# A Perceiver layer on one core: rounding steps of a weight quantiser on GpSimd, its other steps at fixed places, a layer norm in two parts, and finer waits around the queries

## The chip, the core and the metric

The kernel runs on one core of a Trainium2 chip, in one launch. The metric is device time in microseconds (us). The engines are named as the profile names them: PE (TensorE), DVE (VectorE), ACT (ScalarE), POOL (GpSimd) and SP (SyncE, which here only issues DMAs).

## The reference

```python
x = x + cross_attention(layernorm(x), ctx)     # 512 queries, 8192 keys, 16 heads of 32, then an MLP
x = x + local_attention(layernorm(x))          # window 256, rotary positions
x = x + fp4_ffn(layernorm(x))                  # weights and activations quantised to FP4 in blocks of 16
...
q = (x @ Wq + bq);  k = (y @ Wk + bk);  v = (y @ Wv + bv)
...
scale = max(max(abs(xb)) / 6.0, 1e-12)         # one for each block of 16
q = GRID[searchsorted(MID, abs(xb / scale))] * sign(xb) * scale   # GRID = 0 .5 1 1.5 2 3 4 6
```

`x` is 512x512, `ctx` is 8192x384. The FFN's three weights are 1408x512 each.

## The kernel before

The program is a row of stages. The change is in the first, "project" (0 to 342.8 us of the span): it turns `ctx` into keys and values and writes them to DRAM, computes the queries from `layernorm(x)`, takes the maxima of a part of the first head's scores, and beside all this quantises the FFN's weights for the last stage. A stage ends with a barrier of all five engines: nothing of "attend" starts before every engine has done its part of "project".

**PE and its readers.** `ctx` goes by in 16 blocks of 512 rows, two blocks a pass (`two_blocks(i)`, blocks 2i and 2i+1, u = 0 and 1). Of a block PE does `keys` (4 groups g of 9 matmuls into two PSUM banks `k_ps`), `next_y` (12 transposes of the next block into `yT_ps`) and `values` (4 tiles t of 9 matmuls into two banks `v_ps`). ACT reads `k_ps` twice (`kf` in float32, `k_hi` in float16), `yT_ps` once (`yT_hi`) and `v_ps` (into `v`). DVE forms the low halves: `key_low` (`kf - k_hi`, both in SBUF) and `y_low` (`yT_ps - yT_hi`). PE's `maxima` computes, from block 2 on, four tiles of scores into the three banks of `yT_ps` and a fourth, once in a block (`VALUES_1`, after values tile t = 1) and in blocks 3, 8 and 10 a second time (`VALUES_3`, after t = 3); DVE reduces each to its maximum, ACT exponentiates the fourth. So these tiles wait for `y_low` to have read `yT_ps`, and `next_y` for their reductions. The last pass does `keys` of both blocks before most of the values and has tiles at `KEYS_2` and `VALUES_2` too.

**The quantiser.** 24 units (i, w): 8 slices of 3 weights, 128x704 each. The steps of a unit: `scales` on DVE (block maxima, scale, its reciprocal), POOL's multiplication (`qn`), `rounder` on DVE (two operations on `qn`, giving `qr`), `add` and `subtract` of `qr` on DVE (`qs`, `grid`: the sum rounds), POOL's multiplication by the scale (`w_whole`), `halves` on DVE (`w_out`, two operations). DVE takes one step from the list `STEPS` behind each of the first three `key_low` of a block, and the others after `y_low`:

```python
STEPS += [(scales, w)] + ([(halves, w - 1)] if w else []) + [(rounder, w), (add, w), (subtract, w)]
...
key_low(i, u, g)
if g < 3:
    quantize(1)
maxima(b - 1, VALUES_3, range(2 * g, min(2 * g + 2, TT)))
```

**The queries.** In block 0 DVE takes the layer norm of `x` (`layer_norm_vector`: statistics, a variance, then, with ACT's square root `sd`, the normalised `xn_q`); ACT's square root (`layer_norm_scalar`) stands between its keys and its `yT_hi` of block 0. After block 1 PE transposes `xn_q` (16 transposes through `v_ps`), ACT copies the four parts out (`xnT_q`), PE does 16 float32 matmuls into `k_ps`, ACT writes `qf` and `q_hi`, DVE `q_lo`; then block 2 begins.

**The order.** Each engine's instructions stand in the order in which they are written; the engines are joined by semaphores. SP stores keys and values and loads `ctx` and weight slices in an order of its own, which the change leaves.

Of the kernel before, what the change touches and what calls it, by code (L numbers as in the profile page):

```python
# [22 lines left out]
ALU = mybir.AluOpType  # L23
ACT = mybir.ActivationFunctionType
AX = mybir.AxisListType
# [5 lines left out]
P = 128  # L31
# [103 lines left out]
def perceiver(nc, a, out):  # L135

    with ExitStack() as whole:
# [121 lines left out]
        def layer_norm_vector(dve, chain, var_ready, sd_ready, k, xn, xn_ready, first=0, tiles=range(TT)):  # L259

# [7 lines left out]
            nc.vector.tensor_scalar(ve[:], mv[:, :, 1], EPS, None, ALU.add).then_inc(var_ready, 1)  # L268
            dve.wait_ge(sd_ready, k)
# [6 lines left out]
            for t in tiles:  # L276
                nc.vector.tensor_scalar(xn[:, t, :], x[:, t, :], mv[:, t, 0:1], r2[:, t:t + 1],  # L277
                                        ALU.subtract, ALU.mult).then_inc(xn_ready, 1)

# [16 lines left out]
        with ExitStack() as st:  # L296
# [16 lines left out]
            qscale = sb("qscale", [P, UB])  # L313
# [45 lines left out]
            q_done = sem("q_done")  # L359
# [137 lines left out]
            def _(pool):  # L497
# [3 lines left out]
                def unit(i, w):  # L501
# [3 lines left out]
                    wait(pool, q_done, 3 * i + w)  # L505
# [5 lines left out]
                    wait(pool, q_done, 3 * i + w + 1)  # L511
                    wait(pool, halved, 3 * i + w)
                    nc.gpsimd.tensor_tensor(w_whole[:].rearrange("p (b e) -> p b e", e=QB),  # L513
                                            grid[:].rearrange("p (b e) -> p b e", e=QB),
                                            qscale[:].unsqueeze(2).to_broadcast([P, UB, QB]),
# [5 lines left out]
                pool.wait_ge(wq_ready, 3)  # L521
# [9 lines left out]
            def _(act):  # L531
# [88 lines left out]
            def _(dve):  # L620
# [23 lines left out]
                def scales(i, w):  # L644
# [5 lines left out]
                    wait(dve, wq_ready, 3 * i + w)  # L650
                    chain.link(nc.vector.tensor_scalar(qscale[:], amax[:], 1.0 / 6.0, 1e-12, ALU.mult, ALU.max))
                    chain.link(nc.vector.reciprocal(qinv[:], qscale[:]))
                    nc.vector.tensor_scalar(qinv[:], qinv[:], BELOW, None, ALU.mult).then_inc(qinv_ready, 1)

                def rounder(i, w):

                    wait(dve, qn_ready, 3 * i + w + 1)
                    chain.link(nc.vector.tensor_scalar(qr[:].bitcast(U32), qn[:].bitcast(U32), EXPONENT, None,
                                                       ALU.bitwise_and))
                    chain.link(nc.vector.tensor_scalar(qr[:], qr[:], 1.0, ROUND, ALU.max, ALU.mult))  # L660

                def add(i, w):
                    chain.link(nc.vector.tensor_tensor(qs[:], qn[:], qr[:], ALU.add))

                def subtract(i, w):
                    wait(dve, wq_ready, 3 * i + w)
                    nc.vector.tensor_tensor(grid[:], qs[:], qr[:], ALU.subtract).then_inc(q_done, 1)  # L667

                def halves(i, w):

                    wait(dve, wq_ready, 3 * i + w + 1)
# [1737 lines left out]
```

## Time and profile before

| | |
|---|---|
| median of 3 runs | 1344.97 us (1344.9 to 1345.64) |
| the profiled execution's own time | 1344.25 us |
| its span, first to last instruction | 1342.5 us |
| PE busy | 1293.7 us, 96% |
| DVE, ACT, POOL busy | 1097.2, 975.0, 711.2 us |
| mean granted clock of PE | 0.996 of full |

The span is the time on the core; the 1.75 us between it and the execution's time lie around it. A busy PE in this profile is one with a matmul under way; matmuls overlap, so one of 0.38 us is followed by the next 0.215 us later.

### The profile page before, as it was taken

What the parts mean: (1) busy time and instruction counts of PE and PEld (TensorE: products, weight loads), DVE (VectorE), ACT (ScalarE), POOL (GpSimd) and SP (SyncE); (2) the same over time, 40 slices, a digit from 0 to 9 for tenths busy, and PEclk for the clock granted to TensorE, in tenths of its full rate; (3) what the DMA queues carried; (4) which work ended last, traced back from release to release, by engine and by line L of the source; (5) the groups of instructions that cost most, each with busy time, mean ns of one, the idle gap of its engine ahead of it and who ended that gap; (6) DMA issues with size and microseconds to landing.
All of it is one profiled execution on the core that took longest, in us unless ns stands there. A gap on an engine that the chain in (4) does not pass through costs nothing. (4 is left out here: it accounts for less than half of the span.)

```text
span 1342.5 us, 39357 instructions
## 1 busy us (share of the span) xinstructions
PE 1293.7 (96%) x16386; PEld 668.1 (50%) x16386; DVE 1097.2 (82%) x1819; ACT 975.0 (73%) x2002; POOL 711.2 (53%) x336
## 2 busy tenths in 40 slices
PE   6999999998999999999999999999999999999998
PEld 4444444444445554555555555555554445576454
DVE  5768888888798888888898888888886755588885
ACT  4454555454899999999999999999999832354332
POOL 0311221222689888988898898889887001111121
PEclk9999999999999999999999999999999999999999
DMA  7667877776533222122212212221210030690000
GB/s 261 195 169 194 220 228 221 200 220 176 164 129 94 70 69 71 39 71 69 62 49 70 69 31 69 69 71 40 71 58 31 4 149 2 139 202 16 1 9 24
DMA packets 127798, 137.49 MB, mean 102 GB/s; under 512 B 44995, under 2 KB 108995, under 8 KB 125699
## 3 DMA queue, kind: packets, MB, share of 16 engines
q1 hardware_dynamic: 127622, 134.98, 35.7%
q8 instruction: 130, 2.13, 0.7%
q14 instruction: 46, 0.38, 0.1%
HBM read 75.70 MB, written 44.17 MB: 89 GB/s over the span
## 5 line engine op out<-in xcount | busy, mean ns | idle before, releaser
L1381 DVE TENSOR_REDUCE early<-attend_banks 128x1 f32<-128x512 f32 x952 | 589.6, 681 | 65.4 <-PE attend_banks L1081 63.9
L1539 POOL TENSOR_TENSOR early<-early,attend_prob 128x1152 f32<-128x1152 f32 x210 | 557.0, 2652 | 42.5 <-ACT attend_prob L1338 22.3
L1338 ACT ACTIVATE attend_prob<-attend_banks 128x512 f32<-128x512 f32 x1024 | 555.9, 601 | 17.6 <-PE attend_banks L1121 9.8
L1121 PE MATMUL attend_banks<-early,k_first 97*32 97x512 f16 x2560 | 267.1, 382 | 2.9 <-ACT attend_prob L1338 1.6
L1081 PE MATMUL attend_banks<-k_first,early 96*32 96x512 f16 x2272 | 213.8, 382 | 0.7
L1121 PE MATMUL attend_banks<-early,attend_k_rest 97*32 97x512 f16 x1536 | 160.7, 380 | 1.1 <-ACT attend_prob L1338 0.9
L1294 ACT ACTIVATE attend_banks<-attend_banks,early 128x512 f32<-128x512 f32 x238 | 160.2, 673 | 0.0
L1081 PE MATMUL attend_banks<-attend_k_rest,early 96*32 96x512 f16 x1536 | 141.7, 380 | 0.0
L1134 PE MATMUL attend_banks<-attend_prob,wkv_area 128*32 128x512 f32 x1024 | 135.8, 592 | 0.0
L1134 PE MATMUL attend_banks<-attend_prob,attend_vh_odd 128*32 128x512 f32 x1024 | 135.3, 592 | 0.0
L1081 PEld LDWEIGHTS attend_banks<-k_first,early 96*32 96x32 f16 x2272 | 74.2, 95 | 101.4 <-DVE early L1381 75.7
L513 POOL TENSOR_TENSOR project_w_whole<-project_grid,project_qscale 128x704 f32<-128x704 f32 x24 | 33.3, 1387 | 172.1 <-DVE project_grid L667 172.1
L1121 PEld LDWEIGHTS attend_banks<-early,k_first 97*32 97x32 f16 x2560 | 83.6, 96 | 48.6 <-ACT attend_prob L1338 36.4
L567 ACT ACTIVATE project_v<-project_v_ps 128x512 f32<-128x512 f32 x64 | 38.1, 597 | 83.9 <-PE project_v_ps L806 83.9
L1145 PE MATMUL attend_banks<-attend_prob,ones 128*32 128x96 f32 x2208 | 95.7, 245 | 0.0
L1145 PEld LDWEIGHTS attend_banks<-attend_prob,ones 128*32 128x32 f32 x2208 | 74.8, 110 | 36.0 <-issue 1.2
L507 POOL TENSOR_TENSOR project_qn<-early,project_qinv 128x704 f32<-128x704 f32 x24 | 38.0, 1584 | 87.7 <-issue 50.2
L549 ACT ACTIVATE early<-project_k_ps,project_bk 128x512 f32<-128x512 f32 x64 | 44.0, 687 | 54.0 <-PE project_k_ps L787 52.1
L1081 PEld LDWEIGHTS attend_banks<-attend_k_rest,early 96*32 96x32 f16 x1536 | 48.4, 95 | 67.4 <-DVE early L1381 50.9
L804 PE MATMUL project_v_ps<-project_w_hi,project_yT_hi 128*128 128x512 f16 x192 | 73.5, 383 | 5.6 <-ACT project_v L567 5.6
L787 PE MATMUL project_k_ps<-project_yT_hi,project_w_hi 128*128 128x512 f16 x192 | 72.5, 379 | 2.3 <-ACT project_q_hi L603 1.4
L805 PE MATMUL project_v_ps<-project_w_lo,project_yT_hi 128*128 128x512 f16 x192 | 73.3, 382 | 0.0
(230 smaller groups left out, 1977.9 us busy)
## 6 DMA issues: line engine op xcount, KB each, us to landing
v_scratch<-project_v SPq DMA_DIRECT2D x16, 1024.0 KB, 8.9
early<-in_ctx_dram SPq DMA_DIRECT2D x16, 768.0 KB, 6.3
k_first<-k_scratch SPq DMA_DIRECT2D x36, 256.0 KB, 3.4
k_scratch<-project_k_hi SPq DMA_DIRECT2D x64, 128.0 KB, 3.0
k_scratch<-project_k_lo SPq DMA_DIRECT2D x64, 128.0 KB, 3.2
attend_vh_odd<-v_scratch SPq DMA_DIRECT2D x8, 1024.0 KB, 5.2
wkv_area<-v_scratch SPq DMA_DIRECT2D x7, 1024.0 KB, 5.1
attend_k_rest<-k_scratch SPq DMA_DIRECT2D x24, 256.0 KB, 3.4
```

What stands on the lines that cost most here:

```text
L549: nc.scalar.activation(kf[:, g % 2], k_ps[:, g % 2], ACT.Identity, bias=bk[:, g:g + 1], scale=1.0 / WSCALE).then_inc(kf_ready, 1)
L787: last = nc.tensor.matmul(k_ps[:, g % 2], (w_lo if p == 2 else w_hi)[:, 0, k, cols], (yT_lo if p == 1 else yT_hi)[:, u, k], start=(k, p) = ...
L804: nc.tensor.matmul(v_ps[:, t % 2], yT_hi[:, u, k, cols], w_hi[:, 1, k], start=k == 0, stop=False)
L805: nc.tensor.matmul(v_ps[:, t % 2], yT_hi[:, u, k, cols], w_lo[:, 1, k], start=False, stop=False)
L1081: last = nc.tensor.matmul(pre_ps[c * HD:(c + 1) * HD, bank, :], q_stack[0:KROWS, h, queries], keys_at(s, part * BLK, (part + 1) * BLK)[0:K ...
L1121: last = nc.tensor.matmul(s_ps[c * HD:(c + 1) * HD, s_bank(h, n), :], key_rows[:, c * HD:(c + 1) * HD], q_stack[0:KROWS + 1, h, :], start= ...
L1134: last = nc.tensor.matmul(pv_ps[t * HD:(t + 1) * HD, :], vh[s][:, BT * q + t, :], prob[:, q % PSLOTS, t, :], start=q == 0, stop=q == QUADS ...
L1145: last = nc.tensor.matmul(den_ps[t * HD:(t + 1) * HD, 0:P - HD], ones[:], of_block(prob[:, q % PSLOTS, n, 0:ADDED], t), start=q == 0 and n ...
L1294: nc.scalar.activation(pre_ps[:, bank], pre_ps[:, bank], ACT.Exp, bias=tile_low[:, s, SUM_J, part:part + 1], accum_out=part_sum[:, s, part ...
L1338: nc.scalar.activation(prob[:, q % PSLOTS, t, :], s_ps[:, s_bank(h, BT * q + t)], ACT.Exp).then_inc(p_ready, 1)
L1381: nc.vector.tensor_reduce(tile_low[:, s, j, part:part + 1], pre_ps[:, bank], AX.X, ALU.max, negate=True).then_inc(pre_read, 1)
L1539: nc.gpsimd.tensor_tensor(sums, sums, prob[:, q % PSLOTS, 0:POOL_TILES, 0:ADDED], ALU.add).then_inc(pool_summed, 1)
```

## The change

`add` and `subtract` leave DVE: POOL does them between its two multiplications, each waiting for the one before through `wq_ready`, which now counts three for a unit. `qscale` has two buffers. The list `STEPS` goes: DVE's steps stand at written places, none of them between the last `key_low` of a block and `y_low` (but in the last pass a `rounder` before the last `key_low`), and in a block whose `key_low` share DVE with `VALUES_3` tiles ("crowded") none among the `key_low` at all. The layer norm is cut: its statistics come after block 0's `y_low`, its rest after block 1's keys; ACT's square root after block 0's values. PE waits for each part of the transposed `x`, for each of its copies, and for each bank of queries, where it waited for all of them. The last maximum over tiles (`take_head_max`) stands before the last `halves`.

```diff
                     wait(pool, qinv_ready, 3 * i + w + 1)
-                    wait(pool, q_done, 3 * i + w)
...
-                    wait(pool, q_done, 3 * i + w + 1)
-                    wait(pool, halved, 3 * i + w)
+                    n = 3 * i + w
+                    pool.wait_ge(qr_ready, n + 1)
+                    nc.gpsimd.tensor_tensor(qs[:], qn[:], qr[:], ALU.add).then_inc(wq_ready, 1)
+                    pool.wait_ge(wq_ready, 3 * n + 1)
+                    nc.gpsimd.tensor_tensor(grid[:], qs[:], qr[:], ALU.subtract).then_inc(wq_ready, 1)
+                    pool.wait_ge(wq_ready, 3 * n + 2)
+                    wait(pool, halved, n)
...
                     for u in range(2):
                         keys_out(i, u)
+                        y_high(i, u)
+                        values_out(i, u)
                         if i == 0 and u == 0:
                             layer_norm_scalar(act, var_ready, sd_ready, 1)
-                        y_high(i, u)
-                        values_out(i, u)
...
                 def rounder(i, w):
-                    wait(dve, qn_ready, 3 * i + w + 1)
+                    n = 3 * i + w
+                    wait(dve, qn_ready, n + 1)
+                    wait(dve, wq_ready, 3 * n - 1)
...
-                def add(i, w):
-                    chain.link(nc.vector.tensor_tensor(qs[:], qn[:], qr[:], ALU.add))
-                def subtract(i, w):
-                    wait(dve, wq_ready, 3 * i + w)
-                    nc.vector.tensor_tensor(grid[:], qs[:], qr[:], ALU.subtract).then_inc(q_done, 1)
...
+                    def keys(u, behind):
                         b = 2 * i + u
                         for g in range(G):
                             key_low(i, u, g)
-                            if g < 3:
-                                quantize(1)
                             maxima(b - 1, VALUES_3, range(2 * g, min(2 * g + 2, TT)))
+                            for step, unit, w in behind.get(g, ()):
+                                step(unit, w)
                         maxima(b, KEYS_2)
...
+                    first = [(scales, i, 0)], [(halves, i - 1, 2)] if i else []
+                    if last:
+                        keys(0, {0: first[0], 1: first[1]})
+                        y_low(i, 0)
+                        rounder(i, 0)
+                        maxima(2 * i, VALUES_1)
+                        keys(1, {0: [(scales, i, 1)], 1: [(halves, i, 0)], 2: [(rounder, i, 1)]})
+                        scales(i, 2)
+                        halves(i, 1)
+                        rounder(i, 2)
+                        maxima(2 * i + 1, VALUES_2)
+                        take_head_max()
+                        halves(i, 2)
+                        return
+                    crowded = (2 * i - 1, VALUES_3) in part_at
+                    keys(0, {} if crowded else {0: first[0], 1: first[1]})
+                    y_low(i, 0)
+                    for step, unit, w in (first[0] + first[1] if crowded else []):
+                        step(unit, w)
+                    rounder(i, 0)
+                    maxima(2 * i, VALUES_1)
+                    if i == 0:
+                        dve.wait_ge(x_in, 16)
+                        layer_norm_stats(chain, var_ready)
+                    scales(i, 1)
+                    halves(i, 0)
+                    rounder(i, 1)
+                    crowded = (2 * i, VALUES_3) in part_at
+                    keys(1, {} if crowded else {1: [(scales, i, 2)]})
+                    if i == 0:
+                        layer_norm_rest(dve, chain, var_ready, sd_ready, 1, xn_q, xn_ready)
...
+                    y_low(i, 1)
+                    if crowded:
+                        scales(i, 2)
+                    halves(i, 1)
+                    rounder(i, 2)
+                    maxima(2 * i + 1, VALUES_1)
...
                         wait(pe, khi_ready, n - 1 if g >= 2 else (2 * i + u) * G)
+                        if (i, u) == (1, 0) and g < 2:
+                            pe.wait_ge(qhi_ready, G - 1 + g)
...
-                pe.wait_ge(vs_ready, 2 * BT)
                 pe.wait_ge(khi_ready, 2 * G)
                 for k in range(DK):
-                    if k >= 2:
+                    if k < 2:
+                        pe.wait_ge(vs_ready, 2 * BT - 1 + k)
+                    else:
                         pe.wait_ge(turned_out, k - 1)
...
-                pe.wait_ge(turned_out, DK)
...
                     for k in range(DK):
+                        if g == 0:
+                            pe.wait_ge(turned_out, k + 1)
...
-                pe.wait_ge(qhi_ready, G)
```

On ACT in block 0, behind the last `k_hi` of its keys, there stood before:

```order
L551 ACTIVATE project_k_hi<-project_k_ps,project_bk 128x512
L282 ACT_TABLE_LOAD
L282 ACTIVATE sd<-ve 128x4
L560 ACTIVATE project_yT_hi<-project_yT_ps 128x1536
L567 ACTIVATE project_v<-project_v_ps 128x16x32 x4
```

and now:

```order
L562 ACTIVATE project_k_hi<-project_k_ps,project_bk 128x512
L571 ACTIVATE project_yT_hi<-project_yT_ps 128x1536
L578 ACTIVATE project_v<-project_v_ps 128x16x32 x4
L289 ACT_TABLE_LOAD
L289 ACTIVATE sd<-ve 128x4
```

The square root and its table load moved behind the block's `yT_hi` and four copies of values.

On DVE in block 2 (i = 1, u = 0), from the second `key_low` (`project_k_lo`) on, there stood before:

```order
L638 TENSOR_TENSOR project_k_lo<-early,project_k_hi 128x512
L658 TENSOR_SCALAR project_qr<-project_qn 128x704
L660 TENSOR_SCALAR project_qr<-project_qr 128x704
L638 TENSOR_TENSOR project_k_lo<-early,project_k_hi 128x512
L663 TENSOR_TENSOR project_qs<-project_qn,project_qr 128x704
L638 TENSOR_TENSOR project_k_lo<-early,project_k_hi 128x512
L642 TENSOR_TENSOR project_yT_lo<-project_yT_ps,project_yT_hi 128x1536
L667 TENSOR_TENSOR project_grid<-project_qs,project_qr 128x704
```

and now:

```order
L649 TENSOR_TENSOR project_k_lo<-early,project_k_hi 128x512
L681 TENSOR_SCALAR project_w_out<-project_w_whole 128x704
L682 SCALAR_TENSOR_TENSOR project_w_out<-project_w_whole,project_w_out 128x704
L649 TENSOR_TENSOR project_k_lo<-early,project_k_hi 128x512 x2
L653 TENSOR_TENSOR project_yT_lo<-project_yT_ps,project_yT_hi 128x1536
L673 TENSOR_SCALAR project_qr<-project_qn 128x704
L675 TENSOR_SCALAR project_qr<-project_qr 128x704
```

The rounding (`qr`) moved behind `y_low` (`yT_lo`), the sum and the difference left the engine, and the halves of the unit before (`w_out`) came forward.

On POOL a unit was two instructions and is four; the first unit now:

```order
L513 TENSOR_TENSOR project_qn<-early,project_qinv 128x704
L519 TENSOR_TENSOR project_qs<-project_qn,project_qr 128x704
L521 TENSOR_TENSOR project_grid<-project_qs,project_qr 128x704
L524 TENSOR_TENSOR project_w_whole<-project_grid,project_qscale 128x704
L513 TENSOR_TENSOR project_qn<-early,project_qinv 128x704
```

The second and third rows are new on this engine, ahead of the multiplication that `halves` waits for.

## Rows read from the trace of the kernel before

**Rows 1.** Stretches: length; PE, PEld, DVE, ACT, POOL busy (x count); clock, DMA share, GB/s.
```profile
0.00:71.50 71.50, 57.97 (x254) 30.30 (x255) 45.09 (x66) 31.79 (x44) 14.26 (x12) 0.98 0.67 214
71.50:322.30 250.80, 240.71 (x1179) 115.89 (x1180) 210.65 (x330) 130.14 (x206) 57.91 (x39) 1.00 0.75 210
342.80:1120.00 777.20, 772.47 (x13081) 394.09 (x13082) 664.04 (x1095) 722.98 (x1585) 600.33 (x243) 1.00 0.22 68
```

**Rows 2.** Timeline of PE in block 0: start, duration, line, operands, count, [idle before].
```profile
24.58 0.38 PE L806 MATMUL project_v_ps<-project_w_hi,project_yT_lo 128*128 128x512 f16 x1
29.88 0.61 PE L804 MATMUL project_v_ps<-project_w_hi,project_yT_hi 128*128 128x512 f16 x1 [4.91 <-ACT project_v L567]
```

**Rows 3.** Stretches just after that gap; the clock is third from last.
```profile
29.80:33.00 3.20, 3.12 (x8) 1.15 (x9) 3.20 (x6) 0.51 (x2) 0.00 (x0) 0.52 1.06 227
33.00:36.00 3.00, 3.00 (x16) 1.37 (x14) 2.15 (x6) 1.15 (x2) 1.39 (x1) 1.00 0.85 292
```

**Rows 4.** Timeline of ACT in block 0.
```profile
27.79 0.20 ACT L282 ACTIVATE sd<-ve 128x4 f32<-128x4 f32 x1 [5.00 <-DVE ve L268]
27.90 1.43 ACT L560 ACTIVATE project_yT_hi<-project_yT_ps 128x1536 f16<-128x1536 f32 x1
```

**Rows 5.** Timeline of PE around the queries.
```profile
51.88 0.38 PE L806 MATMUL project_v_ps<-project_w_hi,project_yT_lo 128*128 128x512 f16 x1
53.00 1.06 PE L833 MATMUL project_v_ps<-ident,late 128*128 128x128 f32 x8 [0.73 <-issue]
...
56.14 14.00 PE L841 MATMUL project_k_ps<-late 128*128 128x512 f32 x32 [0.69 <-ACT late L594]
71.50 0.39 PE L787 MATMUL project_k_ps<-project_yT_hi,project_w_hi 128*128 128x512 f16 x1 [1.36 <-ACT project_q_hi L603]
```

**Rows 6.** Waits of PE, 71.5 to 323 us: total, times, longest.
```profile
PE project_yT_ps L767 <- issue: 4.4, 5, 0.9
PE project_yT_ps L743 <- issue: 2.9, 3, 1.9
PE project_yT_ps L767 <- DVE early L682: 1.5, 2, 0.8
```

**Rows 7.** Timeline of ACT, DVE and PE in block 6.
```profile
155.72 1.45 ACT L560 ACTIVATE project_yT_hi<-project_yT_ps 128x1536 f16<-128x1536 f32 x1
...
158.60 1.75 DVE L642 TENSOR_TENSOR project_yT_lo<-project_yT_ps,project_yT_hi 128x1536 f16<-128x1536 f32 x1
...
160.45 0.81 PE L767 MATMUL project_yT_ps<-k_first,early 96*128 96x512 f16 x3 [0.88 <-issue]
```

**Rows 8.** Groups of instructions by line, 0 to 460 us: busy, mean ns, idle before.
```profile
L1539 POOL TENSOR_TENSOR early<-early,attend_prob 128x1152 f32<-128x1152 f32 x35 | 92.7, 2649 | 6.6 <-ACT attend_prob L1338 3.3
L638 DVE TENSOR_TENSOR project_k_lo<-early,project_k_hi 128x512 f16<-128x512 f32 x64 | 49.5, 773 | 15.5 <-ACT project_k_hi L551 14.9
L513 POOL TENSOR_TENSOR project_w_whole<-project_grid,project_qscale 128x704 f32<-128x704 f32 x24 | 33.3, 1387 | 172.1 <-DVE project_grid L667 172.1
L667 DVE TENSOR_TENSOR project_grid<-project_qs,project_qr 128x704 f32<-128x704 f32 x24 | 21.2, 885 | 0.3
L663 DVE TENSOR_TENSOR project_qs<-project_qn,project_qr 128x704 f32<-128x704 f32 x24 | 21.2, 884 | 0.1
```

**Rows 9.** Timeline of POOL and DVE in block 7.
```profile
172.25 1.39 POOL L513 TENSOR_TENSOR project_w_whole<-project_grid,project_qscale 128x704 f32<-128x704 f32 x1 [7.15 <-DVE project_grid L667]
172.59 1.60 DVE L638 TENSOR_TENSOR project_k_lo<-early,project_k_hi 128x512 f16<-128x512 f32 x1 [0.42 <-ACT project_k_hi L551]
```

**Rows 10.** Timeline of DVE and PE at the stage's end.
```profile
323.87 0.69 DVE L638 TENSOR_TENSOR project_k_lo<-early,project_k_hi 128x512 f16<-128x512 f32 x1 [1.27 <-ACT project_k_hi L551]
334.38 0.82 PE L767 MATMUL project_yT_ps<-k_first,early 96*128 96x512 f16 x3 [1.37 <-DMA k_scratch<-project_k_lo]
...
338.34 1.88 DVE L682 TENSOR_REDUCE early<-project_yT_ps 128x1 f32<-128x512 f32 x3
...
342.81 0.40 PE L1121 MATMUL attend_banks<-early,k_first 97*32 97x512 f16 x4 [1.30 <-PEq L296]
```

More of the change, by code:

```diff
@@ L257, in load_keys, with layer_norm_stats @@
             sp.dma_start(dst[2 * HD:3 * HD], k_dram[h, 0:HD, keys]).then_inc(k_in[s][c], 16)
-        def layer_norm_vector(dve, chain, var_ready, sd_ready, k, xn, xn_ready, first=0, tiles=range(TT)):
+        def layer_norm_stats(chain, var_ready, first=0):
             for t in range(first, TT):
@@ L268, in layer_norm_vector, with layer_norm_rest @@
             nc.vector.tensor_scalar(ve[:], mv[:, :, 1], EPS, None, ALU.add).then_inc(var_ready, 1)
+        def layer_norm_rest(dve, chain, var_ready, sd_ready, k, xn, xn_ready, tiles=range(TT)):
             dve.wait_ge(sd_ready, k)
@@ L278, in layer_norm_vector @@
                                         ALU.subtract, ALU.mult).then_inc(xn_ready, 1)
+        def layer_norm_vector(dve, chain, var_ready, sd_ready, k, xn, xn_ready, first=0, tiles=range(TT)):
+            layer_norm_stats(chain, var_ready, first)
+            layer_norm_rest(dve, chain, var_ready, sd_ready, k, xn, xn_ready, tiles)
         def layer_norm_scalar(act, var_ready, sd_ready, k):
@@ L358, in perceiver @@
             qn_ready = sem("qn_ready")
-            q_done = sem("q_done")
+            qr_ready = sem("qr_ready")
             wq_ready = sem("wq_ready")
@@ L520, in _ @@
                     unit(0, w)
-                pool.wait_ge(wq_ready, 3)
+                pool.wait_ge(wq_ready, 9)
                 pool.wait_ge(b2_in, 16)
@@ L683, in maxima, with take_head_max @@
                                                     negate=True).then_inc(pre_read, 1)
-                STEPS = []
-                for w in range(3):
-                    STEPS += [(scales, w)] + ([(halves, w - 1)] if w else []) + [(rounder, w), (add, w), (subtract, w)]
-                STEPS.append((halves, 2))
+                def take_head_max():
+                    dve.wait_ge(pre_read, EARLY_TILES)
+                    nc.vector.tensor_reduce(neg_max[:, 0], tile_low[:, 0], AX.X, ALU.min).then_inc(max_ready, 1)
                 def two_blocks(i, last):
-                    steps = iter(STEPS)
-                    def quantize(count):
-                        for _ in range(count):
-                            part, w = next(steps)
-                            part(i, w)
-                    def keys(u):
+                    def keys(u, behind):
                         b = 2 * i + u
@@ L724, in two_blocks @@
-                    assert next(steps, None) is None
+                    first = [(scales, i, 0)], [(halves, i - 1, 2)] if i else []
[12 more added lines that the diff above has]
+                        return
```

37 lines of the change are left out of this document (11 added, 26 removed).

## The prediction

> **What bounds the kernel now.** I read the stretches first [rows 1]: in attention PE is busy 772 of 777 us and ACT 723, and the change does not touch it, so 777 us and what follows stay. "Project" is also PE's: in the steady passes (blocks 2 to 15, 71.5 to 322.3 us) it is busy 240.7 of 250.8 us. DVE is busy 210.7 there, POOL 57.9. So taking work from DVE is worth at most what PE waits for DVE. The reader is to see three places where PE waits: 10.1 us spread over the steady passes (250.8 - 240.7), and, among the 13.5 us before block 2 (71.50 - 57.97), one long gap in block 0 and a string of small ones around the queries. A fourth is the stage's end, where the barrier adds up what is late. The gaps then come from the timeline of PE and its waits, and for each I ask what the engine that ended it was doing.
>
> **Block 0: the layer norm.** PE starts a matmul of the values at 24.58 and the next at 29.88 [rows 2], 5.30 us where 0.215 is usual: 5.1 lost. It waited for ACT to empty a bank. ACT had been idle for 5.00 us, waiting for DVE's variance, before a square root of 0.20 us, and only then came `yT_hi`, 1.43 us [rows 4], and the copies that free the banks. After the gap the granted clock is at 0.52, the lower of the two levels: 8 matmuls in 3.2 us, where at the upper level 16 take 3.0 [rows 3]. Eight at the upper level need 1.7 with the last one's tail, so 1.5 more is lost. Sum 6.6. Now ACT goes on from 22.8 at the latest (27.79 - 5.00) with `yT_hi` to 24.2 and one copy of 512 columns (under 0.7, as 1536 take 1.43) to 24.9, and the table load no longer stands ahead of them; the wait of PE at 24.8 is gone or 0.1. Next in line is `y_low`, which DVE now does ahead of the statistics; PE wants it 18 matmuls later (28.7), and DVE, free of the layer norm, has it by about 25 to 26. The variance is then ready before ACT has copied the last values, so the square root delays block 1's `kf` by its own 0.2. **-6.6**; if the second half of the layer norm, now after block 1's keys and behind POOL's longer units, were late for the transposes, up to 1 of it would come back.
>
> **The queries.** From the last matmul of block 1's values (51.88) to block 2's first (71.50) are 19.6 us [rows 5]; 16 transposes and the 14.0 us of query matmuls are needed. First wait: the transposes start at 53.00, for ACT's last copy of values; the new first four use the other bank, free already. The last transposes then end at about 54.7 (ACT's copy of tile 0 and a transpose group follow each other, 0.6 and 0.45 us by estimate from 1.06 for eight records) and the matmuls begin there, not at 56.14, as each waits for its own part: 1.4. Last wait: block 2 started 1.36 us idle behind the last `q_hi`; now its first bank waits for the third `q_hi`, written 3.5 us earlier (14.0 / 4): 1.4 to 1.5. **-3.0**, bounds 2 to 3.3. DVE's `q_lo`, SP's twelve loads of `q_stack` behind it, and the first score tiles then stand about 1.4 us later relative to block 2; if that were late, the stall is at most that 1.4.
>
> **The steady passes.** PE's waits there [rows 6] fall into sorts:
> - Five at score tiles, 4.4 in all, that the profile gives to "issue". Block 6 shows one [rows 7]: `yT_hi` ends at 157.17, `y_low` starts at 158.60 and ends at 160.35, the tiles start at 160.45 after 0.88 idle. DVE spent the 1.4 us in between on the quantiser's sum and two `key_low`, put off by `rounder`. All five are in the first block of a pass. In the new order nothing stands between the last two `key_low` and `y_low`: it can start at 157.2 and end at 158.95, 0.6 before PE asks (160.45 - 0.88 = 159.57). **-4.4.**
> - Three at transposes, 2.9: the first 1.9 in the pass with block 3's second tiles, two of about 0.5 in the passes of blocks 8 and 10. DVE interleaved the reductions with quantising steps; the new order keeps these out of crowded blocks. **-2.6.**
> - Two at second tiles, 1.5, released by DVE's reductions, which stood behind `subtract` and `scales`, and this behind POOL. Now `rounder` alone, two operations, stands there. **-1.5.**
> - The rest, 1.2 or so, I leave: transfers.
>
> So 8.5 can go. DVE gets 24 x (0.885 + 0.884) = 42.4 us less in the whole stage [rows 8]. POOL gets two operations more for each of 24 units. Their price isn't in the trace: the multiplications of 128x704, whose second input is one value for 16, take 1.39; 1152 columns with two full inputs take 2.65 [rows 8], so 1.62 by columns. I take 1.6 (two full inputs), bounds 1.39 and 2.65. POOL's chain from `rounder` to `w_whole` is then 2 x 1.6 + 1.39 = 4.6 us and a unit 6.0; 18 of a pass of about 36 us (250.8 us are seven, the last one short), so POOL is no bound, and each unit's chain (4.6, the next `qn` 1.4, `rounder` about 1.1, so 7.1 by estimate) fits three times.
>
> What comes back is that POOL works longer beside DVE. While POOL's multiplication ran from 172.25 to 173.64, a `key_low` begun at 172.59 took 1.60 us, to 0.55 behind POOL's end, where it usually takes 0.69 [rows 9]: held. The mean of `key_low` is 0.773 [rows 8], 5 us in 64. With POOL busy twice as long, and `scales` of the third unit put between the second and third `key_low` of a pass's second block, there the last `key_low` may find POOL at `qn`: 1.4 late, and with 0.6 of slack `y_low` 0.8 late for PE. I count this once or twice in the six passes before the last, 1.0 in all. **Steady sum -7.5**, bounds -3.7 (held in all six, 0.8 each) and -8.8.
>
> Against this change speaks a rule of the Trainium skill, Perfetto Trace Analysis, section Optimizing Scalar/DVE Operations: GpSimd and VectorE share a read port, so moving operations between them might not help. The held `key_low` agrees with it; `y_low` and the reductions are not seen held in this trace, and they are most of what PE waits for. By the rule the steady term would be 0 and the sum 10.6; by the rows it is 18.1.
>
> **The stage's end.** The last `key_low` is at 323.87; SP's stores of those keys have to land before the last tiles, which start at 334.38, 1.37 idle [rows 10]. DVE reads them only from 338.34, 3.0 behind PE's last one, as the quantiser's steps stand before; then the head's maximum, a row of matmuls, the barrier, attention at 342.81. In the new order scales, two halves and a rounder come before, done by about 334 by my count (after the reductions of `KEYS_2` tiles at 327), so the reductions follow the tiles and end near 337.3; PE's ten warming transposes end at 339.6, so the row starts 1.5 earlier. Against it: `rounder` in front of the last `key_low` may delay the stores by up to 1.0. And the last unit's POOL chain (4.6), `halves` and its store now stand at the end, done at about 341, just where the barrier would be. **-1.1**, bounds +1 and -1.6.
>
> **Sum.** 6.6 + 3.0 + 7.5 + 1.1 = 18.2. The profiled execution (1344.25, span 1342.5) would go to 1326.05; it lies 0.72 under the median of 1344.97, so the median goes to **1326.8 us**.
>
> **Rivals.**
> 1. *DVE gains no time where it matters* (POOL holds it as the rule above has it): block 0, queries and end stay, 6.6 + 3.0 + 1.0 = 10.6; 1334.4 us. For: `key_low` held now, twice the POOL time. Against: `y_low` and reductions aren't. 0.22.
> 2. *More goes than I count*: no new hold, 8.8 steady, 3.3, 1.6, and the low clock at the start of attention, if PE comes to it without so long a gap (about 1.5 of 3.4 us): 6.6 + 3.3 + 8.8 + 1.6 + 1.5 = 21.8; 1323.2 us. 0.18.
> 3. *Slower*: POOL's chain becomes the wait of every block. If the sum and difference take 2.65 each (a chain of 6.7 and a unit of 8.1) and DVE, waiting in order at `halves` and `rounder`, comes to `key_low` late, ACT cannot write `kf` (two buffers) and PE waits for `k_ps`. From 0.8 us a block over 13 blocks on it eats 10.6; at 1.5 us a block it gives -10.6 + 19.5 = +8.9, 1353.9 us. For: `key_low` stands behind three waits on POOL in a pass's second block. Against: a unit has 12 us, a third of a pass. 0.07.
> 4. *It only moves the block 0 gap*: PE then waits for the late `xn_q` and at the stage's end for the last halves, and POOL holds DVE: about 1344 us. 0.05.
> My forecast: 0.48.
>
> **How the numbers follow.** The likeliest alone spans 1325 to 1333 (1.3 and 0.5 less, 3.8 and 2.1 more, by the bounds of the steady passes and the end). The range to hold 8 in 10 takes in rival 2 with the least of its terms and rival 1 with the end's loss (1334.4 + 2): 1320 to 1337. A change under 0.2% (2.7 us) is about what a measurement cannot tell from none here. Faster: 0.48 + 0.22 + 0.18 = 0.88; same 0.05; slower 0.07.
>
> **What would show it.** In the profile of after: no gap near 25 us and no clock of 0.5 there; block 2's keys at about 61.9 instead of 71.50; POOL's two new groups at about 1.6 us; no PE waits at score tiles in first blocks, a few of up to 1 us in second blocks; attention starting about 18 us earlier, at 324.6, and as long as before. I am wrong if `key_low` comes to a mean over 1.1 us or if DVE's idle time behind POOL stands ahead of it, if PE's waits for `y_low` only change blocks, or if the barrier is ended by DVE or SP.

## The result, and the profile after

| | before | after |
|---|---|---|
| median | 1345.31 us (1344.9 to 1346.67, 4 runs) | 1333.75 us (1331.46 to 1335.99, 4 runs) |
| ratio | | 0.9914, 95% interval 0.9900 to 0.9929 |
| span of the profiled execution | 1342.5 us | 1333.1 us |
| first matmul of attention | 342.81 us | 334.68 us |

The change makes the kernel faster by 11.6 us (0.7 to 1.0%). The forecast was 1326.8: the sign and the range hold, 7 us of the 18.2 did not come. The two profiled executions are 9.4 us apart, not 11.6 (that of the changed kernel is the second longest of its four), so the rows below add up to 9.4. The time is within 0.7 us of what the first rival gives (1334.4), so two questions remain: which 7 us, and whether that rival's reason is the right one.

First the stretches of the changed kernel: block 0, block 1 with the queries, all from block 2 to the attention, and of this blocks 4 and 5, and the last pass with the stage's end (length; busy time of PE, PEld, DVE, ACT, POOL; clock, DMA share, GB/s).

```profile
12.55:29.82 17.27, 17.02 (x84) 8.29 (x85) 14.80 (x23) 9.53 (x13) 4.84 (x3) 1.00 0.82 283
29.82:63.09 33.27, 32.82 (x133) 16.03 (x132) 26.09 (x35) 16.73 (x26) 19.80 (x11) 1.00 0.71 207
63.09:334.68 271.59, 258.30 (x1261) 125.60 (x1260) 229.91 (x313) 137.82 (x221) 139.40 (x84) 0.98 0.74 207
...
100.78:144.02 43.24, 38.03 (x178) 18.01 (x177) 34.59 (x46) 18.40 (x30) 21.12 (x14) 0.92 0.69 191
...
290.88:334.68 43.80, 39.57 (x193) 19.31 (x192) 32.53 (x48) 20.31 (x35) 21.96 (x14) 0.96 0.67 193
```

The kernel before, over the stretch from block 2 to the attention, and block 0 and block 1 with the queries:

```profile
11.41:35.25 23.84, 18.67 (x85) 8.58 (x85) 18.87 (x37) 10.70 (x15) 3.05 (x2) 0.93 0.80 260
35.25:71.50 36.25, 33.22 (x133) 15.99 (x132) 24.36 (x28) 16.74 (x26) 10.88 (x5) 1.00 0.55 166
71.50:342.81 271.31, 256.32 (x1260) 123.89 (x1261) 225.60 (x353) 137.14 (x219) 62.23 (x42) 1.00 0.75 208
```

The reader is to see three things. Block 0 goes from 23.84 to 17.27 and the queries' stretch from 36.25 to 33.27, as forecast. From block 2 on nothing is gained: 271.31 before, 271.59 after. And there DVE, with 40 instructions fewer, is busy *longer*, 229.91 instead of 225.60. The pass of blocks 4 and 5, at 43.24, is the worst (37.57 before).

What PE waits for in that stretch (total, times, longest), to be put beside [rows 6]:

```profile
PE project_yT_ps L787 <- issue: 7.7, 3, 5.2
PE project_yT_ps L787 <- DMA k_scratch<-project_k_lo: 2.3, 1, 2.3
PE project_yT_ps L787 <- DMA k_first<-project_k_hi: 1.1, 1, 1.1
```

All that [rows 6] shows is gone: the five score-tile waits in first blocks, the three at transposes, the two at second tiles. In their place stand three others at score tiles, all in second blocks (5, 7 and 13), 7.7 us in sum.

DVE's and POOL's groups in the changed kernel show where DVE's time went:

```profile
L649 DVE TENSOR_TENSOR project_k_lo<-early,project_k_hi 128x512 f16<-128x512 f32 x64 | 60.6, 962 | 28.3 <-ACT project_k_hi L562 28.0
L682 DVE SCALAR_TENSOR_TENSOR project_w_out<-project_w_whole,project_w_out 128x704 f16<-128x704 f32 x24 | 33.1, 1380 | 0.8
L681 DVE TENSOR_SCALAR project_w_out<-project_w_whole 128x704 f16<-128x704 f32 x24 | 20.8, 867 | 0.4 <-POOL project_w_whole L524 0.4
L666 DVE TENSOR_SCALAR project_qinv<-project_qinv 128x44 f32<-128x44 f32 x24 | 13.7, 572 | 0.8
L664 DVE TENSOR_SCALAR project_qscale<-project_amax 128x44 f32<-128x44 f32 x24 | 8.6, 360 | 0.8
L519 POOL TENSOR_TENSOR project_qs<-project_qn,project_qr 128x704 f32<-128x704 f32 x24 | 43.3, 1804 | 88.2 <-DVE project_qr L675 88.2
L521 POOL TENSOR_TENSOR project_grid<-project_qs,project_qr 128x704 f32<-128x704 f32 x24 | 42.5, 1772 | 1.9
```

and the same groups before (`key_low` is in [rows 8], 49.5):

```profile
L674 DVE SCALAR_TENSOR_TENSOR project_w_out<-project_w_whole,project_w_out 128x704 f16<-128x704 f32 x24 | 27.7, 1156 | 0.8
L658 DVE TENSOR_SCALAR project_qr<-project_qn 128x704 uint32<-128x704 uint32 x24 | 12.5, 521 | 9.0 <-POOL project_qn L507 9.0
L673 DVE TENSOR_SCALAR project_w_out<-project_w_whole 128x704 f16<-128x704 f32 x24 | 12.5, 520 | 12.0 <-POOL project_w_whole L513 12.0
L651 DVE TENSOR_SCALAR project_qscale<-project_amax 128x44 f32<-128x44 f32 x24 | 4.5, 187 | 7.5 <-POOL project_w_whole L513 7.0
```

`key_low` is longer by 11.1 us, the halves by 5.4 and 8.3, `qscale` by 4.1, `qinv` by 9.2 (4.5 before, like `qscale`): 38.1 us, while instructions of 42.4 left. Where they are longer because POOL runs beside them, I call them held.

Last, the worst place, DVE, POOL and PE in blocks 4 and 5 (start, duration, line, operands, [idle before]):

```profile
111.54 1.76 DVE L653 TENSOR_TENSOR project_yT_lo<-project_yT_ps,project_yT_hi 128x1536 f16<-128x1536 f32 x1 [0.73 <-ACT project_yT_hi L571]
...
122.46 0.97 DVE L666 TENSOR_SCALAR project_qinv<-project_qinv 128x44 f32<-128x44 f32 x1
...
126.86 2.77 DVE L649 TENSOR_TENSOR project_k_lo<-early,project_k_hi 128x512 f16<-128x512 f32 x2
...
132.59 2.47 DVE L649 TENSOR_TENSOR project_k_lo<-early,project_k_hi 128x512 f16<-128x512 f32 x2
134.98 1.75 DVE L653 TENSOR_TENSOR project_yT_lo<-project_yT_ps,project_yT_hi 128x1536 f16<-128x1536 f32 x1
...
122.00 1.39 POOL L524 TENSOR_TENSOR project_w_whole<-project_grid,project_qscale 128x704 f32<-128x704 f32 x1
...
127.64 0.69 ACT L560 ACTIVATE early<-project_k_ps,project_bk 128x512 f32<-128x512 f32 x1 [3.79 <-DVE project_k_lo L649]
...
136.83 1.44 PE L787 MATMUL project_yT_ps<-k_first,early 96*128 96x512 f16 x3 [5.21 <-issue]
```

Block 4 is crowded, so all its quantising steps stand between `y_low` (111.54) and block 5's first `key_low` (126.86). ACT has waited 3.79 for that `key_low`, and everything behind it is late. Between block 5's second and third `key_low` stand the third unit's scales, another 3.0 us (129.6 to 132.6). So `y_low` is late for both reasons, and PE, which needs `y_low` before the score tiles, stops for 5.21. Then it runs at the lower level of its clock (0.52 from 136.8 to 142.0). One held instruction is seen whole: `qinv`, 44 columns, usually 0.19, starts at 122.46 and ends at 123.43, 0.04 behind POOL's multiplication.

### The profile page after: what moved, and what is told of

It is laid out like the page before. It is cut to its first block and busy times, and to the rows that moved or that the text cites. A ratio compares the mean times of both kernels' runs of the same rounds, so it can differ in the third digit from the quotient of the medians.

```text
span 1333.1 us, 39363 instructions
## 1 busy us (share of the span) xinstructions
PE 1294.7 (97%) x16386; PEld 676.7 (51%) x16386; DVE 1099.3 (82%) x1771; ACT 973.5 (73%) x2002; POOL 798.7 (60%) x384
## 5 line engine op out<-in xcount | busy, mean ns | idle before, releaser
L578 ACT ACTIVATE project_v<-project_v_ps 128x512 f32<-128x512 f32 x64 | 38.1, 598 | 90.1 <-PE project_v_ps L829 89.9
L519 POOL TENSOR_TENSOR project_qs<-project_qn,project_qr 128x704 f32<-128x704 f32 x24 | 43.3, 1804 | 88.2 <-DVE project_qr L675 88.2
L649 DVE TENSOR_TENSOR project_k_lo<-early,project_k_hi 128x512 f16<-128x512 f32 x64 | 60.6, 962 | 28.3 <-ACT project_k_hi L562 28.0
```

Of the source, the lines that this page charges most:

```text
L649: nc.vector.tensor_tensor(k_lo[:, u, g], kf[:, g % 2], k_hi[:, u, g], ALU.subtract).then_inc(klo_ready, 1)
```

## The experiments

Two theories. **Theory 1 (hold):** POOL's two new operations hold DVE's instructions, so DVE gains no time, and that is the missing 7 us. **Theory 2 (placement):** it is the new places of DVE's steps, whatever they last. All times are medians, each against the kernel before in the same session (1344.8 to 1346.0). A difference under 2 us between two runs cannot be told from none: the intervals reach 1.2 to 1.5 thousandths to each side.

| run | us | ratio to before, 95% |
|---|---|---|
| e1_start_alone | 1335.93 | 0.9936 (0.9922 to 0.9951) |
| e2_scales_behind | 1333.34 | 0.9912 (0.9899 to 0.9926) |
| e3_sum_on_dve | 1348.58 | 1.0018 (1.0006 to 1.0031) |
| e4_idle_pool | 1378.43 | 1.0249 (1.0235 to 1.0263) |
| e5_two_passes | 1323.06 | 0.9836 (0.9823 to 0.9850) |
| e6_end_too | 1323.18 | 0.9837 (0.9824 to 0.9851) |
| e7_no_sum | 1326.67 | 0.9859 (0.9845 to 0.9873) |
| e8_pass_2 | 1326.37 | 0.9861 (0.9847 to 0.9874) |
| e9_order_dve | 1333.94 | 0.9922 (0.9908 to 0.9935) |
| e10_order_no_sum | 1321.14 | 0.9825 (0.9812 to 0.9839) |

The expectations give DVE's busy time as the sum of the instructions' own durations (243.9 for the changed kernel); the rows of the stretches leave overlaps out (229.91). Differences come out nearly alike (20.8 and 19.3 us between e3 and the changed kernel).

**e1: the start alone.** The kernel before, with the layer norm, ACT's order and PE's waits of the change.

```diff
+if i == 0 and u == 1:
+    layer_norm_rest(dve, chain, var_ready, sd_ready, 1, xn_q, xn_ready)
 y_low(i, u)
+if i == 0 and u == 0:
+    layer_norm_stats(chain, var_ready)
...
-pe.wait_ge(turned_out, DK)
+if g == 0:
+    pe.wait_ge(turned_out, k + 1)
```

> The kernel before, with only the layer norm's two halves moved, the ACT order of block 0 and the finer waits around the queries; the quantiser is as before. Both theories: block 0 keeps its 6.6 us and the queries their 3.0, so 1335.7 us (1334 to 1337.5), 9.6 under the kernel before. If so, the quantiser's part of the change (16 of the 18.2 us were not all its own: 8.6 of them) brings about 2 us, not 8.6. If this run lies near 1338 or above, the start alone brings less than read and the quantiser's part is worth more than 2.

1335.93, as expected. The quantiser's whole part of the change brings some 2 us (1335.93 to 1333.75, or 1.5 if each is taken against its own session) where 8.6 were forecast. From block 2 to the attention e1 is like the kernel before (271.31):

```profile
62.77:334.00 271.23, 256.32 (x1261) 123.94 (x1260) 225.60 (x353) 138.29 (x221) 62.18 (x42) 1.00 0.75 208
```

**e3 and e7: the sum on DVE again, and nowhere.** Both keep the change's places; in e3 the two operations stand directly behind each `rounder`, and the waits count accordingly.

```diff
-nc.gpsimd.tensor_tensor(qs[:], qn[:], qr[:], ALU.add)...
-nc.gpsimd.tensor_tensor(grid[:], qs[:], qr[:], ALU.subtract)...
+chain.link(nc.vector.tensor_tensor(qs[:], qn[:], qr[:], ALU.add))          # e3 alone
+nc.vector.tensor_tensor(grid[:], qs[:], qr[:], ALU.subtract)...            # e3 alone
```

> The changed kernel with its places and waits, but the rounding's addition and subtraction on DVE again. Theory 1: the lengthened instructions fall back, key part near 0.80 us mean (0.96 in the changed kernel), halves' second near 1.16, qinv near 0.2, so DVE's busy time stays within 5 us of the changed kernel although it has 42 us more instructions; the time is within 3 us of the changed kernel. Theory 2 (the move is worth its 42 us, only the places cost): DVE's busy time rises by about 40 us and the time by 5 to 15 us.

> The changed kernel without the rounding's addition and subtraction on any engine (POOL's last multiplication reads the first one's product: the weights stay unrounded, the rest as it was). The run with both on DVE has 264.7 us of DVE's busy time from block 2 to the attention, 37.2 of it in these 42 instructions, the changed kernel 243.9. Theory 1 (POOL's two hold DVE's other instructions): DVE's busy time falls to about 227.5, 16.4 below the changed kernel, and the time by 7 to 11 us, to 1323 to 1327. Theory 2 (no hold by these two): DVE's busy time stays at 240 or above and the time within 3 us of the changed kernel's 1333.8.

The stretch from block 2 to the attention, first e3, then e7:

```profile
64.44:343.92 279.48, 257.81 (x1261) 125.36 (x1260) 249.19 (x355) 137.00 (x221) 65.70 (x42) 0.99 0.72 200
```

```profile
62.01:324.99 262.98, 256.81 (x1262) 125.69 (x1260) 211.21 (x313) 137.83 (x221) 63.95 (x42) 0.99 0.76 213
```

DVE's busy time is 249.2 with the sum on DVE, 229.9 on POOL, 211.2 nowhere. So of the 38.0 us that the two operations take of DVE in this stretch, POOL's doing them gives back 18.7 as hold, and 19.3 stay gained. Neither theory's figure for DVE in e3 came: "within 5" and "about 40", measured 19.3. The first theory's "within 3 us" fell too: moving the sum is worth 14.8 us there. Its other half, that POOL's two operations hold DVE, came as forecast (e7: 18.7 less DVE time, 7.1 us less time).

And e3 is 12.7 us *slower* than e1, with the same instructions on the same engines. So with the sum on DVE the new places cost 12.7 us, and in the new places the move pays 14.8: what the quantiser's part brought, some 2 us, is their difference. Two limits: no run has the sum on POOL in the places of before, so what the move alone is worth there stays open. And of the 12.7 and 14.8 the traces show 8.3 (279.48 against 271.23) and 7.9 (against 271.59) in this stretch. Of the rest of the 14.8, some lies at the start of the attention, whose first 12 us hold 124 matmuls in e3 (clock 0.87) and 184 in the changed kernel (1.00); why e3 enters it so was not followed. Groups of DVE in e3, to be put beside those of before:

```profile
L645 DVE TENSOR_TENSOR project_k_lo<-early,project_k_hi 128x512 f16<-128x512 f32 x64 | 54.5, 873 | 17.2 <-ACT project_k_hi L558 17.1
L680 DVE SCALAR_TENSOR_TENSOR project_w_out<-project_w_whole,project_w_out 128x704 f16<-128x704 f32 x24 | 33.1, 1380 | 0.8
L679 DVE TENSOR_SCALAR project_w_out<-project_w_whole 128x704 f16<-128x704 f32 x24 | 20.8, 866 | 0.0
L668 DVE TENSOR_SCALAR project_qr<-project_qn 128x704 uint32<-128x704 uint32 x24 | 12.4, 517 | 0.0
```

Before, DVE stood idle 9.0, 12.0 and 7.5 us for POOL's products. In the new places it no longer waits (0.0), but works on something else beside POOL's multiplications and is held by them: 8.3 and 5.4 on the halves, 5.0 on `key_low`. Where 28.5 us of idle time stood, 18.7 us of hold stand. So of the 38.1 us by which instructions are longer in the changed kernel about half comes with the places, and the other half (`qscale`, `qinv`, 6.1 of `key_low`) with POOL's two operations.

**e4: two idle operations on POOL.** The kernel before, with two operations behind each unit's last multiplication, whose results nobody uses.

```diff
+for more in range(2):
+    pool.wait_ge(wq_ready, 3 * (3 * i + w) + more + 1)
+    nc.gpsimd.tensor_tensor(qs[:], grid[:], grid[:], ALU.add).then_inc(wq_ready, 1)
```

> The kernel before, with two more operations of 128x704 float32 on POOL behind each unit's last multiplication, whose results nobody reads (the next unit's addition waits for them, 10 us later). Theory 1: key parts, the second of the halves and the small scalar operations of the scales lengthen by 15 to 40 us in all, and key tiles stall more: plus 2 to plus 6 us. Theory 2: nothing on the path waits for POOL's two more, so within 1 us, and DVE's durations as before.

32.4 us slower than before. The groups:

```profile
L654 DVE TENSOR_SCALAR project_qscale<-project_amax 128x44 f32<-128x44 f32 x24 | 19.7, 821 | 9.0 <-POOL project_w_whole L513 8.6
L656 DVE TENSOR_SCALAR project_qinv<-project_qinv 128x44 f32<-128x44 f32 x24 | 16.5, 689 | 0.8
L641 DVE TENSOR_TENSOR project_k_lo<-early,project_k_hi 128x512 f16<-128x512 f32 x64 | 53.1, 829 | 13.9 <-ACT project_k_hi L554 12.8
L677 DVE SCALAR_TENSOR_TENSOR project_w_out<-project_w_whole,project_w_out 128x704 f16<-128x704 f32 x24 | 31.8, 1327 | 0.8
L667 DVE TENSOR_TENSOR project_qs<-project_qn,project_qr 128x704 f32<-128x704 f32 x24 | 21.2, 884 | 0.1
```

and what PE waits for at score tiles, to be put beside the 4.4, 5, 0.9 of [rows 6]:

```profile
PE project_yT_ps L770 <- issue: 21.3, 10, 3.1
```

`qscale` is 15.2 us longer than before, `qinv` 12.0, `key_low` 3.6, the halves' second 4.1: 34.9 in all. The addition that waits for the idle operations shows 0.1 idle, and DVE's waits for POOL's products are those of before (9.0 and 12.0 us; 8.6 instead of 7.0 ahead of `qscale`), so hardly anything waits for them; they hold. The kind of effect is theory 1's, the size more than five times what I gave it: in the order of before, DVE's steps stand among the `key_low` and ahead of `y_low`. ACT waits 15.9 us for `key_low` instead of 1.9, PE 21.3 at score tiles instead of 4.4, and the clock over the stretch from block 2 on is 0.96 instead of 1.00. The time grows about as much as DVE is held.

**e2, e8 and e5: the places.** e2 puts the third unit's scales behind `y_low` in all second blocks; e8 takes the changed kernel and moves the steps of blocks 4 and 5 alone; e5 is both, and in block 3 the maxima of the first tiles ahead of the halves.

```diff
-keys(1, {} if crowded else {1: [(scales, i, 2)]})           # e2, e5
+keys(1, {})
 y_low(i, 1)
+scales(i, 2)
...
+if spread: scales(i, 0)                                     # e8, e5: spread is true for blocks 4 and 5
 keys(0, {} if crowded else {0: first[0], 1: first[1]})
 y_low(i, 0)
-for step, unit, w in (first[0] + first[1] if crowded else []):
-    step(unit, w)
+if spread: halves(i - 1, 2)
 rounder(i, 0)
 maxima(2 * i, VALUES_1)
 scales(i, 1)
-halves(i, 0)
-rounder(i, 1)
+if not spread: halves(i, 0); rounder(i, 1)
+keys(1, {0: [(halves, i, 0)], 2: [(rounder, i, 1)]} if spread else ...)
```

> The changed kernel, with the third unit's scales behind the transposes' split in every second block instead of between two key parts. Theory 1 (POOL holds DVE's two-input operations): the three stalls at key tiles near 94, 175 and 285 us shrink only by what the scales' own 1.9 us put ahead of the key parts, and as they are 1.25 to 1.6 each they go: minus 3 to minus 4.5 against the changed kernel, and held time on DVE stays near 55 us. Theory 2 (placement, not the hold): the same minus 4, but the held time plays no part. The run tells whether these stalls come from the scales at all: if they stay, both are wrong there.

> The changed kernel with the steps of blocks 4 and 5 alone placed otherwise: the first scales ahead of block 4's key parts, the first halves behind block 5's first key part, the second rounder behind its third, the third scales behind the split. The changed kernel takes 43.24 us for this pass, 5.7 more than before, with one stall of 5.2 us and the half clock behind it. If the order of the steps is the cause: 35.5 to 37.5 us, minus 6 to 7.5, so 1326 to 1328. If the held key parts alone are: above 40 us, and 1331 or more.

> The third unit's scales behind the split in every second block (as the run before, with 1333.3 us), and in addition the two passes that still stall there: in block 3 the maxima of the first score tiles ahead of the halves and the rounder; for block 4 the first scales ahead of its key parts, and the halves and rounder of block 5 between its key parts instead of ahead of them. That run took 39.99 and 40.92 us for these passes, against 36.30 and 35.43 of passes with as many score tiles and no stall. If the order of DVE's steps makes these stalls: 36.3 to 37 and 35.4 to 37, the time 1324 to 1327. If DVE is simply full there (36.8 us of work held and all in a pass of 35.4), the second stays above 37 and the time above 1328.

Both theories expected 3 to 4.5 us of e2, and its time is no better (1333.34). In its trace the expected part is there: the stretch from block 2 to the attention is 266.90 instead of 271.59, but what follows takes 2.2 us longer (1000.6 and 998.4). Its stretch, in this blocks 4 and 5, and PE's waits:

```profile
63.40:330.30 266.90, 255.50 (x1262) 125.47 (x1260) 230.36 (x313) 138.00 (x221) 142.31 (x84) 0.99 0.75 209
...
103.39:144.31 40.92, 37.28 (x178) 17.87 (x176) 34.81 (x45) 18.43 (x30) 17.91 (x12) 0.96 0.65 185
```

```profile
PE project_yT_ps L785 <- issue: 3.6, 1, 3.6
PE project_yT_ps L785 <- DVE early L690: 2.6, 1, 2.6
```

From block 6 on no pass stalls any more (35.43 us with two score-tile groups, 36.30 with three, from start to start of their keys), so those stalls did come from the scales. But in block 3 the second tiles now wait 2.6 for the maxima of the first, which stand behind the scales, and blocks 4 and 5 still stall (3.6 instead of 5.2, 40.92 us instead of 43.24). The wait that I put near 94 us is not one of them: it is mostly the transfer of `k_first` (1.1), which the forecast had left out as a transfer.

e8 changes the order of one pass only: the pass goes from 43.24 to 35.62 us, and the time by 7.4, to 1326.37, as expected.

```profile
99.91:135.53 35.62, 35.59 (x177) 17.48 (x176) 28.34 (x40) 18.74 (x30) 15.50 (x11) 1.00 0.78 217
```

It moves the third unit's scales too, which by e2 are 2.3 of the 7.6 us. And e7, with neither operation on POOL, takes 41.25 us for this pass in the change's order:

```profile
99.24:140.49 41.25, 38.70 (x177) 18.15 (x176) 31.93 (x46) 18.41 (x30) 9.33 (x6) 0.92 0.70 198
```

So 5.6 us of this stall (41.25 against 35.62) stay without POOL's two operations, and 2.0 come by their hold: here the order is the larger part.

e5 has both passes mended, 37.10 and 35.62, and takes 1323.06, 1 us under the expected range. DVE in blocks 4 and 5 of e5, at the place of the worst stall above:

```profile
119.18 0.97 DVE L666 TENSOR_SCALAR project_qinv<-project_qinv 128x44 f32<-128x44 f32 x1
121.47 0.75 DVE L649 TENSOR_TENSOR project_k_lo<-early,project_k_hi 128x512 f16<-128x512 f32 x1 [1.32 <-ACT project_k_hi L562]
...
127.30 2.05 DVE L649 TENSOR_TENSOR project_k_lo<-early,project_k_hi 128x512 f16<-128x512 f32 x1 [0.25 <-ACT project_k_hi L562]
```

The `key_low` waits for ACT (1.32), not ACT for it. One is still held, takes 2.05 and delays `y_low`; PE does not stop.

**e6: the end.** In the last pass the second rounder behind the last `key_low`, on top of e5.

```diff
-keys(1, {0: [(scales, i, 1)], 1: [(halves, i, 0)], 2: [(rounder, i, 1)]})
+keys(1, {0: [(scales, i, 1)], 1: [(halves, i, 0)], 3: [(rounder, i, 1)]})
```

> As e5_two_passes, and in the last pass the second unit's rounder behind the last key part instead of ahead of it. The rounder holds that key part by 1.0 us, its rows go out behind it, and the score tiles near 322 us wait for these rows (2.3 us): minus 0.9 to 1.2 us against e5_two_passes, if the rows are what is late there; no difference, if something else is.

No difference in the time (1323.18), where 0.9 to 1.2 us were expected. PE's waits at the end, of e5 and then of e6:

```profile
PE project_yT_ps L793 <- DMA k_scratch<-project_k_lo: 1.9, 1, 1.9
PE attend_banks L1151 <- PEq L303: 1.2, 1, 1.2
```

```profile
PE attend_banks L1151 <- PEq L303: 2.7, 1, 2.7
PE project_yT_ps L793 <- DMA k_scratch<-project_k_lo: 1.3, 1, 1.3
```

The tiles wait 0.6 less for the rows, and PE then waits 1.5 more at the barrier (`PEq`). The clock in the last pass is 1.00 instead of 0.96, and the pass with the stage's end is 0.8 shorter (42.71 and 43.54), but attention and the rest are 3.1 longer in this trace (1000.3 and 997.2). So the rows were late, and whether anything is gained stays within the spread. In e6 the last `halves` end at 319.34 and SP issues the store and the last values behind them until 320.26; PE, done by 318.3, starts the attention at 321.01. I read the longer wait as the last unit's chain through POOL ending the barrier; it was not tried.

**e9 and e10: the order of e5, with the sum on DVE, and nowhere.** The edits of e3 and e7 on e5.

> The order of e5_two_passes (1323.1 us), but the rounding's addition and subtraction on DVE. With the changed kernel's order the same swap raised DVE's busy time from 243.9 to 264.7 us and the time by 14.8 us. If the order alone made the gain: within 3 us of e5_two_passes, 1321 to 1326. If DVE's time counts: DVE's busy time near 263 us for seven passes, 37.6 us each where PE needs 35.4 to 36.3, so it bounds each pass: plus 10 to 15, 1333 to 1338.

> The order of e5_two_passes, with the addition and subtraction left out (the weights stay unrounded). In the changed kernel's order this took 18.9 us off DVE's busy time and 7.1 off the time. If held time costs by its sum: the same again, 1316. If it costs only where DVE is late for PE: the passes of e5_two_passes stand 1.5 us in all above what PE needs, and the last pass 2.5 above that of the run without the sum, so 1 to 4 us: 1319 to 1322, with DVE's busy time near 224.

The stretch from block 2 to the attention, of e5, e9 and e10:

```profile
63.14:323.16 260.02, 255.41 (x1262) 125.43 (x1261) 228.60 (x313) 138.27 (x221) 141.45 (x84) 0.99 0.77 216
```

```profile
63.60:334.30 270.70, 258.13 (x1263) 125.58 (x1261) 246.16 (x355) 137.55 (x221) 64.97 (x42) 0.99 0.75 209
```

```profile
63.17:320.38 257.21, 253.41 (x1261) 125.25 (x1260) 212.21 (x313) 138.42 (x221) 62.49 (x42) 1.00 0.78 217
```

Both came as expected, and the runs form a table (time, and in brackets the stretch from block 2 to the attention, us):

| sum and difference | on DVE | on POOL | nowhere |
|---|---|---|---|
| the change's order | 1348.58 (279.48) | 1333.75 (271.59) | 1326.67 (262.98) |
| e5's order | 1333.94 (270.70) | 1323.06 (260.02) | 1321.14 (257.21) |

In e5's order DVE is held nearly as long as in the change's (16.4 us, 228.60 less 212.21, and 18.7), yet against no sum at all this costs 2.8 us of the stretch instead of 8.6, and 1.9 of the time, which cannot be told from none, instead of 7.1. So neither theory alone is right: the hold takes DVE's slack, and the order decides whether PE meets the remainder.

## Why the forecast was right in sign and 7 us off

- **Block 0, -6.6:** 23.84 to 17.27, -6.57. No gap, no half clock. Right.
- **The queries, -3.0:** 36.25 to 33.27, -2.98. Right; block 2 starts at 63.09, and 1.1 of the distance to the forecast 61.9 is a later first matmul (12.55 instead of 11.41; other runs start at 11.20 to 12.85).
- **The steady passes, -7.5: wrong.** Blocks 2 to 13 went from 226.5 to 227.8 us, +1.3. The removals were right: all 8.8 us of [rows 6] are gone, 0.9 of them in block 14 and so outside these blocks. Two steps on the other side failed. "The new order keeps these out of crowded blocks" counted what left the transposes and not where the steps went: behind `y_low`, ahead of the next block's first `key_low`, where with the scales of block 5 they cost 5.2 and, by the lower clock, some 2.4 (12 matmuls in 5.0 us, at 0.215 each 2.6). e8 shows the order of this one pass to be worth 7.4 us, as much as was missing. And "once or twice", 1.0, for the third unit's scales was 2.5 (7.7 less 5.2) in blocks 7 and 13, and by e2 about 2.3 more in block 5. The sum comes out: -7.9 for the waits that left, +7.7 and +2.4, +0.4 for a longer wait for `k_first`, and -1.3 of PE's busy time in blocks 8 to 11 (37.05 us in each of the two passes before, 36.30 and 36.45 after) make +1.3. PE's waits for `y_low` only changed blocks, which the forecast had named as a sign against it.
- **POOL's price, 1.6:** 1.67 undisturbed, 1.80 and 1.77 in the mean. Right.
- **The hold:** I had seen it on `key_low` alone (mean 0.962, inside the 1.1 that I set). It also takes the small scalar operations of the scales and both halves, 27 of the 38 us, none of which the forecast priced; by e3 the 13.7 on the halves come with the places, not with POOL's two operations.
- **The end, -1.1:** last pass and end 44.83 to 43.80, -1.0. The size agrees by luck: 0.9 of it is block 14's wait, which the forecast has among the steady passes. Of its own terms the 1.5 for the reductions came, the rows kept the tiles waiting 2.3 instead of 1.4, and the clock over the pass was 0.96 instead of 1.00.
- **Rival 1** (0.22) gave 1334.4 for the reason that DVE gains no time. Its time came, its reason only half: in the change's order the move is worth 14.8 us (e3), and the steady passes gained nothing because the order cost as much. (It counts the end as 1.0, where the sum has 1.1; so 10.6 beside 18.2, and "18.1" beside it.)
- **Rivals 3 and 4:** no wait of every block and no moved gap. **Rival 2**'s 1323.2 is what e5 reaches, by an order that the change does not have.

The rule weighed in the forecast (the Trainium skill, Perfetto Trace Analysis, section Optimizing Scalar/DVE Operations: the two engines share a port, so moving work may not help) agrees with half of DVE's time coming back (18.7 of 38.0). That the move might not help does not hold in these two orders: it is worth 14.8 and 10.9 us (7.9 and 10.7 of the stretch). The Trainium skill's page SBUF — State Buffer, section SBUF: two separate sides, says that the pair of ports is locked for a whole instruction, and names DVE instructions with two SBUF inputs or in a two-port mode as those that contend. The trace agrees with the lock (`qinv` ends 0.04 behind POOL's instruction, however short it is alone); `qinv` has one input, and that it runs in such a mode is not shown by any run here.

## What to carry to other kernels

When steps move to an engine that shares something with the one they leave, price the hold by every instruction that may run beside them, the small ones too, and then ask which of the held ones stands ahead of something that the bounding engine needs. When steps are taken out of a crowded place, write down what they now stand in front of: here the order of one pass cost as much as the whole shortfall. A move and a new order belong in separate runs: here the order cost 12.7 us with the sum on DVE, the move then paid 14.8, and their sum looked like a small gain.

## What the runs showed of the hardware that I had not expected

- A scalar operation of 44 columns with one input, 0.19 us alone, took 0.69 to 0.82 in the mean beside POOL (e4). The reciprocal between the two of them, 0.43, and the reductions from SBUF, 0.88, were never longer in these traces (at most 0.43 and 0.89), though they ran beside POOL too (in the changed kernel at 131.24 and 129.55).
- POOL's addition of a tile to itself took 1.40 us (e4, 172.39 to 175.19 for two), of two different tiles 1.67, so the number of columns alone does not set its price. Beside `key_low` it took up to 2.21 (at 202.80).
- The time from attention's first matmul to the end of the span, whose code no run changes, was between 997.2 and 1004.0 us in the profiled executions, and the first matmul of the keys came at 11.2 to 12.9. Differences of 1 or 2 us between kernels, as of e5, e6 and e10, are within that.
